# Graph layers on one core: where the edge-count matrix is counted, split at destination 640 instead of 1536

**Profile.** How to read it: one execution, slowest core, us unless ns; L and a number is a source line. 1 busy time by engine, 2 the same in 40 slices (tenths; PEclk the granted TensorE clock), 3 DMA queues, 4 the chain that set the end, 5 groups by cost and what they waited for, 6 DMA issues and landing times. The chain is left out here.

```text
span 6924.8 us, 82888 instructions
## 1 busy us (share of the span) xinstructions
PE 4121.6 (60%) x16094; PEld 2544.6 (37%) x16095; DVE 3404.5 (49%) x6559; ACT 803.1 (12%) x2404; POOL 3458.2 (50%) x3349
## 2 busy tenths in 40 slices
PE   6869940005575857777733665888888844444421
PEld 5734410003232334444412553444445433333321
DVE  6866620019897155555546774222112154444465
ACT  1210000001000012121202001001010012222211
POOL 0058877755200057777721202755747637777731
PEclk6579965555697978888855997989989865555555
DMA  4311110001364657777741554667766633333330
GB/s 124 84 50 40 48 30 2 2 22 78 138 254 172 213 141 205 205 214 213 207 97 53 147 153 173 238 220 252 238 230 237 211 101 79 79 78 79 78 53 29
DMA packets 491611, 911.86 MB, mean 132 GB/s; under 512 B 96563, under 2 KB 326184, under 8 KB 451124
## 3 DMA queue, kind: packets, MB, share of 16 engines
q1 hardware_dynamic: 385614, 743.98, 32.9%
q0 software_dynamic: 105824, 165.90, 10.8%
HBM read 686.63 MB, written 222.95 MB: 131 GB/s over the span
## 5 line engine op out<-in xcount | busy, mean ns | idle before, releaser
L2476 POOL DMA_INDIRECT l_gathered<-l_table,l_st x816 | 775.4, 950 | 885.0 <-issue 803.2
L418 POOL DMA_INDIRECT by_src<-src_rec,src_pos x784 | 879.7, 1122 | 573.6 <-ACT attr_turned L720 334.9
L1643 POOL DMA_INDIRECT l_edges_by_src<-l_by_src,l_edges_st x816 | 787.3, 965 | 715.2 <-ACT l_edges_st L1673 447.9
L1643 POOL DMA_INDIRECT l_edges_by_src<-l_q,l_edges_st x816 | 773.9, 948 | 366.0 <-issue 240.2
L2545 PE MATMUL psum<-l_blocks,l_rows 128*128 128x512 f32 (+1 forms) x2016 | 816.5, 565 | 2.3 <-ACT l_rows L2487 2.3
L1707 PE MATMUL psum<-l_rows,l_edges_hot_t 128*128 x1632 | 443.2, 453 | 595.6 <-DVE l_scores L2609 580.9
L1547 PE MATMUL psum<-pair_hot_weight,pair_hot_dst 128*128 128x512 f32 x1200 | 647.9, 682 | 242.8 <-DVE pair_hot_dst L1537 219.9
L2504 DVE TENSOR_SCALAR l_hot<-iota,l_loc,l_weight 128x128 f32<-128x128 f32 x816 | 221.8, 359 | 926.4 <-PE psum L2561 883.2
L1707 PEld LDWEIGHTS psum<-l_rows,l_edges_hot_t 128*128 128x128 f32 x1632 | 379.3, 330 | 659.8 <-issue 659.8
L2545 PEld LDWEIGHTS psum<-l_blocks,l_rows 128*128 128x128 f32 x2016 | 373.5, 199 | 418.8 <-issue 414.0
L2015 PE MATMUL psum<-l_sum_counts,l_sum_rows 128*128 128x512 f32 (+1 forms) x1050 | 410.9, 555 | 130.2 <-DMA l_sum_counts<-counts 75.8
(11 more groups left out here) (462 smaller groups left out, 5689.4 us busy)
## 6 DMA issues: line engine op xcount, KB each, us to landing
l_blocks<-pair_blocks SPq DMA_DIRECT2D x216, 1024.0 KB
l_sum_counts<-counts SPq DMA_DIRECT2D x75, 1600.0 KB, 8.2
pair_blocks<-pair_block SPq DMA_DIRECT2D x25, 3072.0 KB
l_edges_loc<-loc_by_tile SPq DMA_DIRECT2D x416, 128.0 KB, 3.1
l_rows<-l_edges_by_src SPq DMA_DIRECT2D x204, 256.0 KB
l_sum_rows<-l_rows SPq DMA_DIRECT2D x204, 256.0 KB, 2.6
attr_then_counts<-in_edge_attr SPq DMA_DIRECT2D x14, 1568.0 KB
counts<-attr_then_counts SPq DMA_DIRECT2D x13, 1600.0 KB
```

The lines of the kernel that those rows point to most:

```text
L418: pool.indirect_dma_start(table, bass.IndirectOffsetOnAxis(ap=pos[:, e:e + 1], axis=0), rec[:, e, :], None).then_inc(s_out[g % R], 16)
L1643: pool.indirect_dma_start(a[:, r, g, :], None, table_src, bass.IndirectOffsetOnAxis(ap=st[:, r, g:g + 1], axis=0))\
L2476: pool.indirect_dma_start(sent[:, p, g, :], None, by_type, bass.IndirectOffsetOnAxis(ap=st[:, p, g:g + 1], axis=0))\
```

**Old kernel.**

- median of 3 runs: 6918.32 us (6911.89 to 6930.9)
- profiled execution: time / span: 6927.02 us / 6924.8 us
- TensorE busy: 4121.6 us (60%)
- VectorE busy: 3404.5 us (49%)
- GpSimd busy: 3458.2 us (50%)
- the 784 scatter stores (L418), busy: 879.7 us
- the matmuls of the count loop (L953), busy: 386.5 us
- granted TensorE clock over the span: 0.732

**Computes.**

```python
src = jax.random.randint(..., (100000,), 0, 3125)
dst = (3125 * jax.random.uniform(..., (100000,)) ** 2.0).astype(jnp.int32)
_o = jnp.argsort(dst, stable=True); src = src[_o]; dst = dst[_o]

def _L0_gnn_ref(feat, src, dst):
    deg = jax.ops.segment_sum(jnp.ones_like(dst, dtype=feat.dtype), dst, num_segments=N_NODES)
    d_invsqrt = jnp.power(jnp.clip(deg, 1.0, None), -0.5)[:, None]
    h = THETA[0] * feat
    for k in range(1, len(THETA)):
        scaled = feat * d_invsqrt
        agg = jax.ops.segment_sum(scaled[src], dst, num_segments=N_NODES)
        feat = feat - agg * d_invsqrt
        h = h + THETA[k] * feat
    return h
```

**Change tried.** A new constant `KN` = 5 takes the place of `KD` = 12 wherever the count matrix is split. The loop beside the scatter now covers destination windows 5 to 24, and `near_counts` covers windows 0 to 4, with `SN` = 16 of the 24 slots and 640 of the 1536 columns (two PSUM banks in place of three). The layout of the list, `CAPS`, `S` and the count of overflow tiles (edges below destination 1536 that found no slot) stay as they are.

```diff
 CAPS = (7, 3, 2, 2, 2, 2, 1, 1, 1, 1, 1, 1)
 KD = len(CAPS)
+KN = 5
 S = sum(CAPS)
...
# sort_and_count, VectorE (the same bounds on TensorE, ScalarE and the stores)
             v.tensor_scalar(hot_dst[:, bass.ds(place, 1), :].rearrange("p a c -> p (a c)"),
-                            iota[:, bass.ds(b * P + KD * P, P)], shifted[:, 1, bass.ds(t, 1)], None, ALU.is_equal)\
+                            iota[:, bass.ds(b * P + KN * P, P)], shifted[:, 1, bass.ds(t, 1)], None, ALU.is_equal)\
                 .then_inc(s_hot, 1)
...
-            with v.Fori(0, W - KD) as b:
+            with v.Fori(0, W - KN) as b:
...
# near_counts
-    COLS, OVER = KD * P, 4
-    first = [sum(CAPS[:b]) for b in range(KD + 1)]
-    window = [b for b in range(KD) for _ in range(CAPS[b])]
+    COLS, OVER = KN * P, 4
+    first = [sum(CAPS[:b]) for b in range(KN + 1)]
+    SN = first[KN]
+    window = [b for b in range(KN) for _ in range(CAPS[b])]
...
-        hot = k.sb(ctx, "near_hot", [P, 2, 2, S, P], BF16)
+        hot = k.sb(ctx, "near_hot", [P, 2, 2, SN, P], BF16)
...
                     v.tensor_tensor(hot[:, q, f, :, :],
-                                    bc(at[:, f, bass.ds(a, 1), :].rearrange("p a s -> p (a s)").unsqueeze(2), [P, S, P]),
-                                    bc(iota[:, :].unsqueeze(1), [P, S, P]), ALU.is_equal).then_inc(s_hot, 1)
+                                    bc(at[:, f, bass.ds(a, 1), :].rearrange("p a s -> p (a s)").unsqueeze(2), [P, SN, P]),
+                                    bc(iota[:, :].unsqueeze(1), [P, SN, P]), ALU.is_equal).then_inc(s_hot, 1)
...
-                for j in range(S):
+                for j in range(SN):
                     ins = pe.matmul(k.psum[:, q * B * PSUM_BANK + window[j] * P:q * B * PSUM_BANK + window[j] * P + P],
                                     hot[:, q, 0, j, :], hot[:, q, 1, j, :], start=False, stop=False)
```

More of the change, by code:

```diff
@@ L814, in sort_and_count @@
         crow = space[:, NP:2 * NP].rearrange("p (w d) -> p w d", d=P)
-        first_i = k.sb(ctx, "first_tile", [1, W - KD + 1], I32)
-        behind_i = k.sb(ctx, "behind_tile", [1, W - KD], I32)
+        first_i = k.sb(ctx, "first_tile", [1, W - KN + 1], I32)
+        behind_i = k.sb(ctx, "behind_tile", [1, W - KN], I32)
         near_i = k.sb(ctx, "near_tiles", [1, 1], I32)
@@ L910, in vector @@
             step(v.tensor_copy(k.first_dst[:, :], k.ps[5][:, TILE_COLS - PSUM_BANK:TILE_COLS - PSUM_BANK + W + 1]))
-            step(v.tensor_copy(near_i[:, :], k.first_dst[0:1, KD:KD + 1]))
-            step(v.tensor_scalar(first_i[:, :], k.first_dst[0:1, KD:W + 1], k.first_dst[0:1, KD:KD + 1], None,
+            step(v.tensor_copy(near_i[:, :], k.first_dst[0:1, KN:KN + 1]))
+            step(v.tensor_scalar(first_i[:, :], k.first_dst[0:1, KN:W + 1], k.first_dst[0:1, KN:KN + 1], None,
                                  ALU.subtract))
-            step(v.tensor_scalar(behind_i[:, :], first_i[:, 1:W - KD + 1], 1.0, None, ALU.add))
+            step(v.tensor_scalar(behind_i[:, :], first_i[:, 1:W - KN + 1], 1.0, None, ALU.add))
             near = v.value_load(near_i[0:1, 0:1], min_val=0, max_val=TE - 1)
@@ L941, in scalar @@
             act.sem_inc(s_row, B)
-            with act.Fori(0, W - KD) as b:
+            with act.Fori(0, W - KN) as b:
                 for c, col, n in banks:
@@ L946, in scalar @@
                     act.copy(row[:, col:col + n], k.ps[c][:, 0:n]).then_inc(s_row, 1)
-                act.copy(k.deg[:, bass.ds(b + KD, 1)], k.ps[B - 1][:, banks[-1][2]:banks[-1][2] + 1]).then_inc(s_row, 1)
+                act.copy(k.deg[:, bass.ds(b + KN, 1)], k.ps[B - 1][:, banks[-1][2]:banks[-1][2] + 1]).then_inc(s_row, 1)
         def visit(pe, n):
@@ L986, in tensor @@
             pe.sem_inc(s_crow, B)
-            with pe.Fori(0, W - KD) as b:
+            with pe.Fori(0, W - KN) as b:
                 first = pe.value_load(first_i[0:1, bass.ds(b, 1)], min_val=0, max_val=TE - 1)
@@ L1013, in sync @@
             sp.sem_inc(s_out, 16)
-            with sp.Fori(0, W - KD) as b:
+            with sp.Fori(0, W - KN) as b:
                 sp.wait_ge(s_crow, (b + 2) * B)
                 sp.nop(nofuse=True)
-                sp.dma_start(k.counts[:, :, bass.ds(b * P + KD * P, P)].rearrange("w p d -> p w d"), crow[:, :, :])\
+                sp.dma_start(k.counts[:, :, bass.ds(b * P + KN * P, P)].rearrange("w p d -> p w d"), crow[:, :, :])\
                     .then_inc(s_out, 16)
-            sp.wait_ge(s_out, 16 * (W - KD) + 16)
+            sp.wait_ge(s_out, 16 * (W - KN) + 16)
         in_one_block(k, {"gpsimd": gpsimd, "vector": vector, "scalar": scalar, "tensor": tensor, "sync": sync})
@@ L2040, in near_counts @@
         light = k.sb(ctx, "near_light", [P, T, RS])
-        at = k.sb(ctx, "near_at", [P, 2, W, S], BF16)
+        at = k.sb(ctx, "near_at", [P, 2, W, SN], BF16)
         over = k.sb(ctx, "near_over", [P, 3, T])
@@ L2087, in vector @@
             of_tile = over[:, :, :].rearrange("p f t -> p (f t)")
-            of_src = bc(k.iota[:, 0:W].unsqueeze(2), [P, W, S])
-            step(v.scalar_tensor_tensor(at[:, 0, :, :], of_src, -float(P), heavy[:, :, :, 1], ALU.mult, ALU.add))
-            for b in range(KD):
+            of_src = bc(k.iota[:, 0:W].unsqueeze(2), [P, W, SN])
+            step(v.scalar_tensor_tensor(at[:, 0, :, :], of_src, -float(P), heavy[:, :, 0:SN, 1], ALU.mult, ALU.add))
+            for b in range(KN):
                 cols = slice(first[b], first[b + 1])
@@ L2116, in vector @@
             v.wait_ge(s_deg, 1)
-            v.tensor_copy(k.deg[:, 0:KD], k.ps[6][:, 0:KD]).then_inc(s_deg, 1)
+            v.tensor_copy(k.deg[:, 0:KN], k.ps[6][:, 0:KN]).then_inc(s_deg, 1)
             v.wait_ge(s_deg, 2)
```

**Outcome.** The edit hardly moved the run time (-0.22%).

The changed kernel takes 6903.26 us (6893.09 to 6916.08, 37 runs) against 6918.32 us (6904.99 to 6933.81, 37 runs): a ratio of 0.9978, with a 95% interval of 0.9973 to 0.9983. That is 15 us, or 0.2%, faster. The profiled execution took 6899.09 us, with a span of 6897.3 us.

A forecast was written before the change was run, and what follows sets the result against it. The prediction took GpSimd's scatter, slowed by the loop beside it, and then VectorE in the near counts as the bounds. 6918 + 95 - 112 gave 6901 us; the forecast was 6902 us, range 6872 to 6932.

The forecast's parts named there:

- the loop's end: Count loop beside the scatter: with about 448 visits it ends near 1350 us, still inside the scatter.
- 395 us: Count loop beside the scatter: the time that its extra 203 visits take, at up to 2.04 us per visit.
- 112 and 95: Near counts and scatter: 112 us saved in the first, 95 us (79 to 107) lost in the second.
- a full quarter: Scatter: the share of the added 395 us of loop that it loses at the slower store rate, put at 95 us.
- the slower rate: Scatter: GpSimd issues 0.60 stores per us with the count loop beside it, against 0.80 alone.
- The strongest way to slower: Count loop: VectorE runs ahead, one store per two visits; scatter loses 180 us, about 6985 us; chance of slower 0.12.
- 107 us in the pace: Near counts: the period per source window falls from 10.4 to about 6.1 us, which saves 107 us.
- shorter one-hots: Near counts: two one-hots per window take 4.5 us with 16 of 24 slots, in place of 6.7.
- shorter waits for GpSimd's addition: Near counts: the wait of the 128-wide one-hots falls from 3 to 1.2 us per window, scaled with 640/1536 columns.
- 5 us at the ends: Near counts: fewer small steps at both ends of the stage save about 5 us.

**Why the prediction was right.**

- **What bounds the stages.** The prediction said that the scatter of the sorted records ends its stage, not the count loop, and that VectorE sets the pace of the near counts, the stage behind it. Both held. The loop's last visit starts at 1322.7 us, the last of the 784 stores at 1602.5 us. The prediction put the loop's end near 1350 us, but its own terms, 395 us behind 931.4, give 1326. With TensorE's 24 matmuls and three banks kept and only VectorE's and GpSimd's work cut, the near counts were as fast as in the changed kernel but for 15.6 us, 9.7 of it at the two ends.
- **The main cause of the small outcome: most of the gain is paid back in the scatter.** The near counts became 115.0 us shorter (306.3 to 191.3 us from the last store to the filter layer), and the scatter ended 93.3 us later. The prediction gave 112 and 95; a full quarter of its 395 us would have been 99, and 0.24 of 391 us was measured. With the larger loop alone, and the near counts as before, the kernel took 7017.29 us against 6923.22, 94 us more.
- **Why the scatter pays.** In the count loop GpSimd's indirect stores are held up by VectorE's one-hots. This timeline of the changed kernel, in the count loop (start, duration, engine), shows it:

```profile
602.93 1.34 POOL L419 DMA_INDIRECT by_src<-src_rec,src_pos  x1 [0.31 <-issue]
603.10 1.06 DVE L880 TENSOR_SCALAR hot_src<-count_iota,tile_shifted 128x3200 f16 x1 [0.43 <-PE psum L954]
604.07 0.25 DVE L882 TENSOR_SCALAR hot_dst<-count_iota,tile_shifted  x1
604.57 1.22 PEld L954 LDWEIGHTS psum<-hot_src,hot_dst 128*128 x7 [0.47 <-issue]
604.58 1.31 POOL L419 DMA_INDIRECT by_src<-src_rec,src_pos  x1 [0.30 <-issue]
604.60 1.53 PE L954 MATMUL psum<-hot_src,hot_dst 128*128 x7 [0.17 <-issue]
604.72 1.05 DVE L880 TENSOR_SCALAR hot_src<-count_iota,tile_shifted 128x3200 f16 x1 [0.40 <-PE psum L954]
```

  A store that lasts 0.96 us alone lasts 1.31 to 1.34 and ends 0.11 or 0.12 us behind the end of a source one-hot. The next one starts 1.65 us behind it, where stores by themselves follow each other every 1.25 us (40 in 50 us). Here each visit lets one store pass. When the one-hots took a form that writes a sum beside the output, and the source one-hot 960 of its 3200 columns (the kernel leaves out the others), VectorE was as busy (1.21 us per source one-hot) and TensorE's matmuls and the stores of counts stayed in place. Then the stores went out at 0.79 per us and the kernel took 6672.87 us; the scatter lasted 989 us in place of 1210. So the one-hots are shown to be the cause. That it is their form, and not their width, isn't shown by a run of its own. What bears on it is a later stage of the kernel before, where one-hots of 512 columns without the sum, at 1.09 ns per column in place of 0.33, leave other indirect stores at 0.79 per us. The prediction took the slower rate from the trace and didn't name the mechanism. In the Trainium skill, page SBUF — State Buffer, section Who interferes with whom, VectorE and GpSimd share a pair of ports to SBUF as an exclusive lock, and a `tensor_scalar` can take it, but not in "the form that also writes out its accumulator". The runs agree: 0.61 stores per us with the one form, 0.79 with the other.
- **The strongest way to slower** was that fuller windows let VectorE run ahead, with one store per two visits. This happens, but only for a few stores of each destination window. Stores of over 1.7 us number 75 in the 13 windows of the kernel before and 113 in the 20 of the kernel after, 5.8 and 5.7 per window, although a window has 22 visits in place of 19. Over the whole loop 75 to 82 stores pass in 130 us, as before (78 and 79), and the scatter lost 93 us, not 180.
- **The saving of the near counts.** The prediction had 107 us in the pace, mostly from shorter one-hots (2.2 us of each window) and shorter waits for GpSimd's addition (3 down to 1.2 us), and 5 us at the ends. The pace gave 103.2 us (10.44 to 6.18 us per window). The waits were as it had them. In the kernel before, the one-hots of the slots and the 128-wide ones were busy for 210.5 and 39.0 us, where 50 of 3.347 and 30 of 0.24 us would be 174.6: 75 us of waiting, 3.0 us per window. In the kernel after it is 113.4 and 36.7 against 121.2: 29 us, 1.2 per window. But 43 of the 75 us lay in the one-hots of the slots, and only the rest in the 128-wide ones, from which the prediction had read the wait. With the larger loop alone as the base, cutting VectorE's one-hots to 16 slots gave 56.1 us, cutting the addition to 640 columns 43.9, and both together 97.6. The ends gave 11.8 us, not 5: this is the term that was mis-sized. Behind the last one-hot the degree step has 10 matmul instructions in place of 24, and the last copy and addition are narrower; how much each of these gave isn't shown.
- **The sum.** 6918 + 95 - 112 gave 6901 us, 6902 was the forecast, and 6903.26 were measured. So close a number is partly luck. The terms were off by 1.7 us (the scatter), 3.8 (the pace) and 6.8 (the ends), of both signs, and the two profiled executions differ by another 5.8 us behind these stages. A single pair of executions, which may differ by over 20 us of 6900, would not have told this change from none.

**What to carry to other kernels.**

Room beside a GpSimd stage isn't free room for VectorE. Before moving VectorE work beside GpSimd's indirect DMAs, count the stores per microsecond with that work beside them and without it (here 0.61 and 0.80), and charge the moved time with the difference: each microsecond of loop cost 0.24 us of scatter. Then look at the form of VectorE's instruction too. One that takes nearly four times as long per column (1.26 ns against 0.33) but leaves GpSimd alone didn't slow the stores. It isn't free either. The run that showed it made 960 of 3200 columns; all 3200 at 1.26 ns would be about 4 us per visit and 1.8 ms for 447 visits, an estimate from that run, and the loop would then be longer than the scatter.

**What the runs showed of the hardware that I had not expected.**

- The waiting goes in both directions, and a very short instruction can pay for a long one: VectorE's 128-wide one-hot, 0.24 us at the shortest, lasted 3.4 us beside 1536-column additions of GpSimd and 1.5 us beside 640-column ones, which is as long as the shortest of these additions (3.42 and 1.53 us). The 1536-column additions of the kernel before took 3.42 us at the least and 9.87 at the most; that VectorE's instructions make up the difference is likely and not shown one by one.
- The `tensor_tensor` one-hots, with two inputs, wait for the addition too: the median of 2.279 us rose to 3.618 at the most in the changed kernel. The same section of the Trainium skill's page SBUF — State Buffer says that two SBUF inputs contend with a GpSimd instruction that reads SBUF, and these rows agree.
- Even the kernel of before loses much to this: its scatter lasts 1117.5 us (391.7 to 1509.2), where the narrower one-hots that also write a sum had 989.0 with a longer loop beside it.
